# A decoder layer on eight cores: mixed inputs for the first chunk, its gate in two parts, and ten one-row matmuls at the start

## The chip, the cores and the metric

The kernel runs on the 8 cores of one Trainium2 chip. Each core takes 4 of the 32 sequences and shares nothing with the others. The metric is the device time in microseconds of the slowest core.

## What is computed

One decoder layer over 128 tokens of width 256: a recurrent attention (a WKV scan), a gated recurrence over the context, and a feed-forward part with quantised weights. This change touches the first two.

```python
# attention: xx is the token before x (zero for the first one)
xk = x * mix_k + xx * (1 - mix_k)        # the same for v and r
k, v, r = xk @ W_key.T, xv @ W_value.T, sigmoid(xr @ W_receptance.T)
# per token: a running maximum o, two running sums p and q, y = (A p + B v) / (A q + B)
x = x + (r * y) @ W_output.T
# recurrence, per token t, with q = layernorm(x) and k = v = ctx
r = decay * r + k_t * v_t
inp = (q_t * r) @ Wi.T + bi
gate = sigmoid(inp @ Wg.T + bg)
state = tanh((gate * state + (1 - gate) * inp) @ A.T + inp @ Bm.T)
```

## The kernel before, in words

Tokens are cut into four chunks of 32 steps; a chunk holds 32 steps x 4 sequences = 128 tokens. Only the last line of the recurrence needs the state of the step before. Its 127 steps run one after the other as a loop between TensorE (12 small matmuls, lines 1142 and 1147), ScalarE (one tanh, line 569) and VectorE (lines 759 and 763). Everything else is done a chunk at a time. What chunks 1 to 3 need is put by hand into the steps of the chunk before, by tables of (step offset, function); the work of the first chunk cannot be hidden there and stands in the list `start` of each engine, ahead of step 0. `run` issues `start`, then the steps with what the tables hang on them, then `end`. Each engine works in the order of its list, so an instruction that waits holds up all behind it.

The first chunk goes: statistics and normalisation of x (`stats1`, `rstd` on GpSimd line 463, `norm1`); two transposes (`norm1_T`, line 1153); key, value and receptance (`kvr`, line 1184). The token mix is folded into the weights there: each of wk, wv, wr is scaled twice, into `w_now` by the share and into `w_before` by one minus it, on ScalarE (`mix_weights_now`, line 576), VectorE (line 897) and GpSimd (line 499), and each product is made of both, 16 instructions for one of the three. Then the WKV scans on VectorE (lines 906 to 938) with exponentials on ScalarE, the output product (`att_out`, line 1166), the second normalisation (`stats2`, `norm2`), `retained` (line 959), `inp_mm` and `gate_mm` (line 1160), their evacuations on ScalarE (lines 633 and 641), `gated_inp` (line 382) and `preactivation` (line 1234), which leaves both products of the recurrence that do not need the state in the bank in which the steps add theirs.

`keep_warm` (line 1121) multiplies zeros of f16 into a spare bank. It fills the places where TensorE would wait, and each step up to 1400 columns (`BUSY`), counted by a table `columns`. On ScalarE `start` also holds eight sums over the gate weights of the feed-forward part (line 650), ahead of the second chunk's `evac_k` and the first chunk's `evac_inp`; their data come by the fourteenth load of the SyncE queue.

Of the kernel before, what the change touches and what calls it, by code (L numbers as in the profile page):

```python
# [21 lines left out]
ALU = mybir.AluOpType  # L22
# [4 lines left out]
BATCH, T, D = 32, 128, 256  # L27
# [38 lines left out]
SETS = sorted({s.set for s in CHUNKS})  # L66

# [80 lines left out]
def decoder_layer(nc, x_d, ctx_d, cols_d, wk_d, wv_d, wr_d, wo_d, wi_d, wg_d, a_d, bm_d, wx_d,  # L148
                  bo_d, gate_d, up_d, down_d, out_d):
    with ExitStack() as ctx:  # L150
# [27 lines left out]
        unmix = sb("unmix", [P, 3, H])  # L178
        a32, an, ab = (sb(n, [P, H, D]) for n in ("a32", "an", "ab"))
# [18 lines left out]
        def step_tile(name, s):  # L198
# [5 lines left out]
            for n in ("kseg", "vseg", "oseg", "aseg", "bseg", "bvseg", "pseg", "qseg"))  # L204
# [15 lines left out]
                          for n, w in (("st", 6), ("mv", 2), ("ve", 1), ("rs", 1)))  # L220
# [39 lines left out]
        s_st, s_mv, s_ve, s_rs, s_xn = ([sem(f"{n}{k}") for k in range(3)]  # L260
                                        for n in ("s_st", "s_mv", "s_ve", "s_rs", "s_xn"))

        pe_xnT, s_xnT, s_unmix = sems("pe_xnT", "s_xnT", "s_unmix")
        s_w_now, s_w_before = ([sem(f"{n}_{i}") for i in "kvr"] for n in ("s_w_now", "s_w_before"))
# [48 lines left out]
        def kvr_bank(s, i):  # L313

            return (ps_a, ps_f, ps_gu[0])[i] if s.c == 0 else ps_a
# [6 lines left out]
        def spare_bank(g):  # L322

            return ps_rec[1 - CHUNKS[[s.end > g for s in CHUNKS].index(True)].p]

        def hidden_bank(s, u):

            return (*ps_gu, ps_a, ps_x)[u] if s is LAST else ps_gu[u % 2]

# [3 lines left out]
        def quarter_bank(q):  # L333

            return (*ps_gu, ps_a, ps_rec[LAST.p])[q][:, 0:NK // QUARTERS * LAST.n]
# [6 lines left out]


# [4 lines left out]
        def difference(eng, s, m):  # L348
# [5 lines left out]
            eng.tensor_tensor(hb(dif[m][s.set][:]), a, b, ALU.subtract).then_inc(s_dif[m], 1)  # L354

# [11 lines left out]
        def normalise(eng, s, k, src, dst):  # L367
            n = s.n
            wait(eng, s_rs[k], s.c + 1)
# [9 lines left out]
        def gated_inp(eng, s):  # L379
            wait(eng, s_tau, s.c + 1)  # L380
            w = slice(0, s.n)
            eng.tensor_tensor(ginp[s.p][:, :, w], tau[s.p][:, :, w], inp[s.p][:, :, w], ALU.mult).then_inc(s_ginp, 1)

        def centre3(eng, s):

            wait(eng, s_mv[2], s.c + 1)
# [7 lines left out]
        def _(sp):  # L394
# [9 lines left out]
            weight("wv", wv, wv_d)  # L404
            weight("wr", wr, wr_d)
            load_x(CHUNKS[1])
# [21 lines left out]
        def _(pool):  # L428
# [30 lines left out]
            def rstd(s, k):  # L459

                n = s.n
                wait(pool, s_mv[k], s.c + 1)
                pool.tensor_tensor(ve[k][s.p][0:n], mv[k][s.p][0:n, 1:2], eps[0:n], ALU.add).then_inc(s_ve[k], 1)  # L463
                wait(pool, s_ve[k], s.c + 1)
                pool.tensor_tensor(rs[k][s.p][0:n], ve[k][s.p][0:n], nhalf[0:n], ALU.pow).then_inc(s_rs[k], 1)
# [35 lines left out]

            def carry(s, t_from, t_to, ready, done):
# [6 lines left out]

            def weigh(s):  # L510
                wait(pool, s_exp, 3 * s.c + 2)
                wait(pool, s_kvr[1], s.c + 1)
                pool.tensor_tensor(hb(bvseg[s.set][:, :, :, 1:s.seg]), hb(bseg[s.set][:, :, :, 1:s.seg]),
                                   hb(vseg[s.set][:, :, :, 1:s.seg]), ALU.mult).then_inc(s_bv, 1)
# [13 lines left out]
            def ternary(m, j):  # L528
# [13 lines left out]
                (-28, on_pool(difference), 2), (-25, weigh), (-25, denominator), (-21, on_pool(numerator)),  # L542
# [12 lines left out]
        def _(act):  # L555
# [4 lines left out]
            def step(s, g):  # L560
# [8 lines left out]
                act.activation(state, halves(ps_rec[s.p], s)[:, :, k * B:(k + 1) * B], ACT.Tanh,  # L569
# [18 lines left out]

            def evac_norm(s):
                wait(act, pe_xnT, s.c + 1)  # L590
# [20 lines left out]
            def exp_decay(s):  # L611
                if s.c == 0:
                    act.wait_ge(s_wdec, 1)
                wait(act, s_dif[0], s.c + 1)
# [807 lines left out]
```

## Time and profile before

| | |
|---|---|
| median of 3 runs | 172.67 us (172.61 to 173.52) |
| the profiled execution | 172.56 us |
| its span, slowest core (core 2) | 170.7 us |
| spans of all cores | 169.4 to 170.7 us |
| busy on core 2: PE, DVE, ACT, POOL | 155.0, 125.0, 81.8, 54.7 us |
| step 0's tanh on core 2 | at 30.23 us |

Times in the profile count from the first instruction of the core's span; 1.9 us of the execution lie outside it. PE is TensorE, PEld its weight loads, DVE VectorE, ACT ScalarE, POOL GpSimd, SP SyncE. L569 is line 569 of the kernel before. A matrix product of 32-bit floats stands in the trace as two instructions, each with a weight load of its own.

### The profile page before, as it was taken

How to read it: one execution, taken by the hardware profiler on the slowest of the kernel's cores; microseconds unless marked ns; L12 is line 12 of the kernel's file. 1: busy time of each engine (PE TensorE's matmuls, PEld its weight loads, DVE VectorE, ACT ScalarE, POOL GpSimd, SP SyncE). 2: the span in 40 equal slices, each digit the busy share in tenths (PEclk: the TensorE clock that was granted, in tenths of full speed). 3: DMA queues.
4: the chain of work that ended last, by engine and by line, in shares of the span. 5: the costliest groups of instructions: out<-in, count | busy, mean ns of one | idle time of the engine just before them, and what ended most of it. 6: DMA issues, size and time to landing. Idle time of an engine off the chain costs nothing.

```text
span 170.7 us, 5741 instructions; the slowest of 8 cores (169.4 to 170.7 us)
## 1 busy us (share of the span) xinstructions
PE 155.0 (91%) x2269; PEld 121.7 (71%) x2269; DVE 125.0 (73%) x532; ACT 81.8 (48%) x294; POOL 54.7 (32%) x136
## 2 busy tenths in 40 slices
PE   0498967999999998999999999999999999999883
PEld 0397736678689987887999799668985676556442
DVE  4637865789897588999996899696765457654493
ACT  3406902577266777654533854322462433147241
POOL 4152520622434649754173743230203100000300
PEclk9999999999999999999999999999999999999999
DMA  4999970000000000000000000000000000000000
GB/s 52 276 311 335 342 255 4 2 4 0 6 0 4 2 4 4 0 4 2 4 0 6 4 0 4 31 4 0 6 0 4 6 4 31 0 6 17 14 4 31
DMA packets 3339, 7.59 MB, mean 44 GB/s; under 512 B 496, under 2 KB 1648, under 8 KB 2928
## 3 DMA queue, kind: packets, MB, share of 16 engines
q1 hardware_dynamic: 3312, 7.22, 13.8%
q8 instruction: 18, 0.29, 0.7%
q14 instruction: 9, 0.07, 0.2%
HBM read 6.69 MB, written 0.52 MB: 42 GB/s over the span
## 4 chain that ended last, share of the span: by engine, by line
PE 69%; DVE 17%; ACT 5%; issue 4%; DMA 3%; SPq 0%; POOL 0%; DVEq 0%; ACTq 0%
PE ps_rec L1121 18%; PE ps_rec L1142 14%; PE ps_a L1184 9%; PE ps_rec L1147 8%; PE ps_x L1160 4%; PE ps_rec L1234 4%; DMA wk<-in_wk 3%; PE ps_gu L1276 2%; PE ps_f L1166 2%; DVE gs_hi L759 2%; PE ps_f L1184 2%; PE ps_x L1316 2%; DVE gs_lo L763 1%; PE ps_x L1166 1%; DVE rec L938 1%
## 5 line engine op out<-in xcount | busy, mean ns | idle before, releaser
L1121 PE MATMUL ps_rec<-warm 128*128 128x512 f16 (+2 forms) x237 | 65.0, 346 | 0.0
L569 ACT ACTIVATE ps_ring<-ps_rec 128x8 f32<-128x8 f32 x127 | 20.6, 162 | 61.1 <-PE ps_rec L1147 57.6
L1142 PEld LDWEIGHTS ps_rec<-gs_hi,a_hi 128*128 128x128 f16 x508 | 31.7, 96 | 19.7 <-DVE gs_hi L759 16.1
L1142 PE MATMUL ps_rec<-gs_hi,a_hi 128*128 128x4 f16 x508 | 42.8, 169 | 1.6 <-DVE gs_hi L759 1.3
L1142 PE MATMUL ps_rec<-gs_hi,a_lo 128*128 128x4 f16 x508 | 41.4, 167 | 0.0
L759 DVE SCALAR_TENSOR_TENSOR gs_hi<-tau,ps_ring 128x8 f16<-128x8 f32 x127 | 21.2, 167 | 21.9 <-ACT ps_ring L569 20.6
L1142 PEld LDWEIGHTS ps_rec<-gs_hi,a_lo 128*128 128x128 f16 x508 | 32.8, 97 | 0.1
L1147 PE MATMUL ps_rec<-gs_lo,a_hi 128*128 128x4 f16 x508 | 32.7, 169 | 0.0
L763 DVE TENSOR_TENSOR_SCAN gs_lo<-ps_ring,gs_hi 128x24 f16<-128x24 f32 x127 | 26.2, 207 | 4.3
L1121 PEld LDWEIGHTS ps_rec<-warm 128*128 128x128 f16 x237 | 20.3, 96 | 7.6
L1147 PEld LDWEIGHTS ps_rec<-gs_lo,a_hi 128*128 128x128 f16 x508 | 21.2, 97 | 0.0
L1184 PE MATMUL ps_a<-xnT,w_now 128*128 128x128 f32 x80 | 13.4, 293 | 2.2 <-ACT xnT L591 2.2
L658 ACT ACTIVATE w_in<-w_in,magic,w_rec 128x256 f32<-128x256 f32 x24 | 14.2, 590 | 0.0
L1184 PEld LDWEIGHTS ps_a<-xnT,w_now 128*128 128x128 f32 x80 | 11.9, 204 | 3.0 <-ACT w_now L576 1.9
L1184 PE MATMUL ps_a<-xnT,w_before 128*128 128x128 f32 x80 | 13.0, 288 | 0.0
L532 POOL TENSOR_SCALAR w_q<-w_in 128x256 bf16<-128x256 f32 x24 | 9.5, 404 | 9.5 <-DVE w_in L872 9.4
L1184 PEld LDWEIGHTS ps_a<-xnT,w_before 128*128 128x128 f32 x80 | 12.1, 204 | 0.0
L463 POOL TENSOR_TENSOR ve<-mv,eps 128x1 f32<-128x1 f32 x12 | 3.0, 249 | 20.5 <-DVE mv L878 20.5
L486 POOL TENSOR_SCALAR dq<-hmax,w 128x1 f32<-128x1 f32 x4 | 1.1, 266 | 24.0 <-DVE hmax L1048 24.0
L1276 PE MATMUL ps_gu<-w_q,xqT 128*128 128x256 bf16 x56 | 8.2, 272 | 0.1
L938 DVE RECIPROCAL rec<-den 128x32 f32<-128x32 f32 (+2 forms) x13 | 8.1, 624 | 0.0
L650 ACT ACTIVATE w_abs<-w_in 128x256 f32<-128x256 f32 x19 | 7.7, 406 | 0.0
(189 smaller groups left out, 273.8 us busy)
## 6 DMA issues: line engine op xcount, KB each, us to landing
w_in<-in_gate SPq DMA_DIRECT2D x1, 1024.0 KB, 10.0
w_in<-in_up SPq DMA_DIRECT2D x1, 1024.0 KB, 12.5
w_in<-in_down SPq DMA_DIRECT2D x1, 1024.0 KB, 14.7
xin<-in_x SPq DMA_DIRECT2D x4, 128.0 KB, 9.8
cin<-in_ctx SPq DMA_DIRECT2D x1, 512.0 KB, 6.9
out<-ot SPq DMA_DIRECT2D x4, 128.0 KB, 1.7
wk<-in_wk SPq DMA_DIRECT2D x1, 256.0 KB, 4.4
wv<-in_wv SPq DMA_DIRECT2D x1, 256.0 KB, 5.0
```

The lines of the kernel that those rows point to most:

```text
L532: pool.tensor_scalar(w_q[:, m, w], w_in[:, m, w], -MAGIC, 1.0, ALU.add, ALU.mult).then_inc(s_wq, 1)
L569: act.activation(state, halves(ps_rec[s.p], s)[:, :, k * B:(k + 1) * B], ACT.Tanh, scale=1.0 / PRE_SCALE).then_inc(s_state, 1)
L650: act.activation(w_abs[k % 2][:], w_in[:, m, j * WP:(j + 1) * WP], ACT.Abs, accum_out=w_sum[:, m, j:j + 1])\
L658: act.activation(w, w, ACT.Identity, scale=w_rec[:, m:m + 1], bias=magic[:, 0:1]).then_inc(s_wround, 1)
L759: dve.scalar_tensor_tensor(out=gs_hi[q][:, :, :, 2], in0=tau[s.p][:, :, k * B:(k + 1) * B].rearrange("p h b -> p b h"), scalar=1.0, in1=tr ...
L763: dve.tensor_tensor_scan(gs_lo[q].rearrange("p b h i -> p (b h i)"), triples(g, 1).rearrange("p b h i -> p (b h i)"), gs_hi[q].rearrange(" ...
L938: dve.reciprocal(flat(rec[s.set])[:, w], flat(den[s.set])[:, w])\
L1121: pe.matmul(spare[:, 0:w], warm[:, 0:P], warm[:, 0:w], start=not add, stop=True, skip_group_check=add)
L1142: pe.matmul(out(m), w[:, k2, m * P:(m + 1) * P], gs_hi[q][:, :, k2, 2], start=False, stop=False, skip_group_check=True)
L1147: last = pe.matmul(out(m), a_hi[:, k2, m * P:(m + 1) * P], gs_lo[q][:, :, k2, 2], start=False, stop=(k2 == H - 1), skip_group_check=True)
L1184: last = pe.matmul(kvr_bank(s, i)[:, m * s.n:(m + 1) * s.n], w[:, k, m * P:(m + 1) * P], xnT[:, k, a:a + s.n], start=(not before and k == ...
L1276: last = pe.matmul(hidden_bank(s, u)[0:s.n, UW * m:UW * (m + 1)], xqT[s.p][:, k, 0:s.n], w_q[:, m, k * INNER + UW * u:k * INNER + UW * (u ...
```

## The change

For the first chunk alone the inputs are mixed in place of the weights: ScalarE takes the transposed x out of PSUM once plainly and three times scaled by the share (`evac_first`, `scaled_first`), VectorE adds the token before times one minus the share (`mixed_first`), and `first_kvr` multiplies the raw weights by that, 8 instructions for one of k, v, r instead of 16. The mixed weights are still made for the other chunks, but later and elsewhere: `w_before` of wk and wv on GpSimd, those of wv and wr behind GpSimd's work for the first chunk. The retention table, the second chunk's `norm1` and the product of exponential and v change engines (`retention_decay` and `norm1` to GpSimd, `weighted` to VectorE). The decay's bias moves from ScalarE into `decay_difference` on VectorE. The second chunk's x is loaded ahead of wr.

From `retained` on, the first chunk is done in two parts of 16 steps. Part 0 runs ahead of step 0. Of part 1, `inp_part`, its evacuation and half of the gate's product do as well; the other half (step 0), both products of `preactivation` (steps 1, 3 and 4), the gate's tanh (step 0) and `gated_inp` (step 2) are hung on the first steps. The two parts accumulate in the two banks `ps_rec`. The weights of the recurrence are prepared between other instructions instead of in a row.

TensorE issues nine matmuls of 512 columns on one row of zeros as soon as the zeros are written, and a tenth behind the first transposes. Semaphores of the normalisations are merged, with the same waits.

```diff
+EARLY = 16
             weight("wv", wv, wv_d)
+            load_x(CHUNKS[1])
             weight("wr", wr, wr_d)
-            load_x(CHUNKS[1])
...
+            def scaled_first(i, h):
+                act.activation(x_now[:, i, h], first_xnT(h), ACT.Copy, scale=cols[:, 2 + i, h:h + 1])\
+                    .then_inc(s_x_now, 1)
...
+            def mixed_first(i):
+                dve.wait_ge(s_unmix, 1)
+                for h in range(H):
+                    dve.wait_ge(s_xnT, h + 1)
+                    dve.wait_ge(s_x_now, H * i + h + 1)
+                    dve.scalar_tensor_tensor(out=x_mix[:, i, h], in0=xnT[:, h, 0:FIRST.n], scalar=unmix[:, i, h:h + 1],
+                                             in1=x_now[:, i, h], op0=ALU.mult, op1=ALU.add).then_inc(s_x_mix, 1)
...
+            def first_kvr(i):
+                pe.wait_ge(ld_w[("wk", "wv", "wr")[i]], 16)
+                for k in range(H):
+                    pe.wait_ge(s_x_mix, H * i + k + 1)
+                    for m in range(H):
+                        last = pe.matmul(halves(kvr_bank(FIRST, i), FIRST)[:, m],
+                                         (wk, wv, wr)[i][:, k, m * P:(m + 1) * P], x_mix[:, i, k],
+                                         start=(k == 0 and m == 0), stop=(k == H - 1), skip_group_check=True)
...
+            def project_part(dst, w, src, part, m, start=None):
+                t = part_tokens(part)
+                for k in range(H):
+                    last = pe.matmul(halves(dst, FIRST)[:, m, t], w[:, k, m * P:(m + 1) * P], src[FIRST.p][:, k, t],
...
@@ block.gpsimd
             run(None, start=[
-                (rstd, FIRST, 0), (mix_weights_r, True), (mix_weights_r, False), (rstd, SECOND, 0),
-                (weigh, FIRST), (numerator, pool, FIRST), (gate_y, FIRST),
+                (rstd, FIRST, 0), (retention_decay,), (mix_weights_before, 0), (rstd, SECOND, 0), (norm1, pool, SECOND),
+                (numerator, pool, FIRST), (gate_y, FIRST),
...
+                (mix_weights_before, 1), (mix_weights_r, True), (mix_weights_r, False),
...
@@ block.scalar
             run(step, start=[
-                (mix_weights_now, 0), (evac_norm, FIRST), (mix_weights_now, 1), (evac_k, FIRST),
-                (exp_decay, FIRST), (evac_v, FIRST), (exp_key, FIRST), (exp_bonus, FIRST), (denominator, FIRST),
-                (evac_norm, SECOND), (evac_r, FIRST), (one_more, FIRST), (square_ctx, FIRST),
+                (evac_first, 0), (evac_first, 1), (scaled_first, 1, 0), (scaled_first, 1, 1), (scaled_first, 2, 0),
+                (scaled_first, 2, 1), (mix_weights_now, 0), (evac_k, FIRST), (mix_weights_now, 1),
+                (exp_key, FIRST), (exp_decay, FIRST), (exp_bonus, FIRST), (evac_v, FIRST), (evac_norm, SECOND),
+                (denominator, FIRST), (evac_r, FIRST), (one_more, FIRST), (square_ctx, FIRST),
             ] + [(weight_sum, *mj) for mj in SUM_START] + [
-                (evac_k, SECOND), (evac_inp, FIRST), (evac_gate, FIRST),
+                (evac_k, SECOND), (evac_inp, FIRST, 0), (evac_inp, FIRST, 1), (evac_gate, FIRST, 0),
...
@@ block.vector
             run(step, start=[
-                (stats1, FIRST), (unmixed,), (norm1, dve, FIRST), (mix_weights_before, 0), (constants,),
-                (mix_weights_before, 1), (retention_decay,), (stats1, SECOND), (scan_max, FIRST),
-                (difference, dve, FIRST, 0), (difference, dve, FIRST, 1), (difference, dve, FIRST, 2),
-                (norm1, dve, SECOND), (scan_q, FIRST), (bonus_q, FIRST), (scan_p, FIRST), (bonus_p, FIRST),
-                (reciprocal, FIRST, 0), (quotient, dve, FIRST), (retention, FIRST), (residual1, FIRST),
-                (stats2, FIRST), (norm2, dve, FIRST), (retained, FIRST), (recurrence_weights, 0),
-                (recurrence_weights, 1), (recurrence_weights, 2), (recurrence_weights, 3), (gated_inp, dve, FIRST),
+                (stats1, FIRST), (unmixed,), (norm1, dve, FIRST), (constants,), (mixed_first, 0), (mixed_first, 1),
+                (stats1, SECOND), (mixed_first, 2), (scan_max, FIRST), (difference, dve, FIRST, 1),
+                (decay_difference, FIRST), (difference, dve, FIRST, 2), (scan_q, FIRST), (bonus_q, FIRST),
+                (weighted, dve, FIRST), (scan_p, FIRST), (bonus_p, FIRST), (reciprocal, FIRST, 0),
+                (quotient, dve, FIRST), (retention, FIRST), (recurrence_weights, 0), (residual1, FIRST),
+                (stats2, FIRST), (recurrence_weights, 1), (norm2, dve, FIRST), (recurrence_weights, 2),
+                (retained, FIRST, 0), (retained, FIRST, 1), (recurrence_weights, 3), (gated_inp, dve, FIRST, 0),
...
@@ block.tensor
+            keep_warm(9 * WARM_N, rows=1)
...
+            rest = [(0, gate_part, 1, 1), (1, preactivation_part, 1, False, 0), (1, preactivation_part, 1, False, 1),
+                    (3, preactivation_part, 1, True, 0), (4, preactivation_part, 1, True, 1),
...
-            run(step, start=[(norm1_T, FIRST)]
-                + all_kvr(FIRST, 0) + all_kvr(FIRST, 1) + all_kvr(FIRST, 2)
-                + [(norm1_T, SECOND), (keep_warm, 2 * WARM_N)] + all_kvr(SECOND, 0)
-                + [(keep_warm, 4 * WARM_N), (att_out, FIRST, 0), (att_out, FIRST, 1),
-                (keep_warm, 6 * WARM_N), (norm2_T, FIRST), (keep_warm, 2 * WARM_N), (inp_mm, FIRST, 0),
-                (inp_mm, FIRST, 1), (keep_warm, WARM_N), (gate_mm, FIRST, 0), (gate_mm, FIRST, 1),
...
+            run(step, start=[(norm1_T, FIRST), (keep_warm, WARM_N, ps_rec[1], False, 1)]
+                + [(first_kvr, 0), (first_kvr, 1), (first_kvr, 2), (norm1_T, SECOND), (keep_warm, 4 * WARM_N)]
+                + all_kvr(SECOND, 0)
+                + [(keep_warm, 8 * WARM_N), (att_out, FIRST, 0), (att_out, FIRST, 1),
+                (keep_warm, 6 * WARM_N), (norm2_T, FIRST), (keep_warm, WARM_N), (inp_part, 0), (inp_part, 1), (gate_part, 0, 0),
+                (gate_part, 0, 1), (preactivation_part, 0, False, 0), (preactivation_part, 0, False, 1),
+                (gate_part, 1, 0), (preactivation_part, 0, True, 0), (preactivation_part, 0, True, 1),
```

## Rows read from the trace of the kernel before

**Rows 1.** Part 1 of the profile's page: busy time, share, instructions.

```profile
PE 155.0 (91%) x2269; PEld 121.7 (71%) x2269; DVE 125.0 (73%) x532; ACT 81.8 (48%) x294; POOL 54.7 (32%) x136
```

**Rows 2.** The chain that ended last, first 34 us: start us, us, what.

```profile
7.42 3.75 PE ps_a L1184 x16
11.17 2.86 PE ps_f L1184 x16
...
19.99 1.06 PE ps_x L1166 x4
...
21.07 0.43 DVE x L950
...
24.05 0.60 DVE ret L959
...
29.03 1.16 PE ps_rec L1234 x8
```

**Rows 3.** Timeline, PE: start us, us, line, tile, count [idle before].

```profile
5.18 0.66 PE L1153 MATMUL ps_a<-ident,xn 128*128 128x128 f32 x2 [5.18 <-DVE xn L370]
...
9.26 1.06 PE L1184 MATMUL ps_a<-xnT,w_now 128*128 128x128 f32 x4
10.11 1.06 PE L1184 MATMUL ps_a<-xnT,w_before 128*128 128x128 f32 x4
...
14.30 0.61 PE L1184 MATMUL ps_gu<-xnT,w_before 128*128 128x128 f32 x4
14.75 0.61 PE L1184 MATMUL ps_gu<-xnT,w_now 128*128 128x128 f32 x4
...
23.57 0.44 PE L1153 MATMUL ps_x<-ident,xn 128*128 128x128 f32 x2 [1.25 <-DVE xn L370]
...
24.79 1.13 PE L1160 MATMUL ps_x<-ret,wi 128*128 128x128 f32 x8 [0.34 <-DVE ret L959]
...
32.01 0.75 PE L1121 MATMUL ps_rec<-warm 128*128 128x512 f16 x3
```

**Rows 4.** A matmul of few columns in f32: timeline, then the tile w_tot (ns minimum/median/maximum).

```profile
44.02 0.36 PE L1254 MATMUL ps_gu<-w_tot,ones 128*128 128x2 f32 x2
L1254 PE MATMUL ps_gu<-w_tot,ones x4: 250/250/251, 44.0 to 47.4; 128*128 128x2 f32 x2, 128*128 128x1 f32 x2
```

**Rows 5.** Timeline, ACT, the same columns.

```profile
6.10 0.91 ACT L576 ACTIVATE w_now<-wk,cols 128x256 f32<-128x256 f32 x2 [2.69 <-DMA wk<-in_wk]
...
17.95 0.40 ACT L650 ACTIVATE w_abs<-w_in 128x256 f32<-128x256 f32 x1
...
21.15 0.36 ACT L596 ACTIVATE kseg<-ps_a 128x256 f32<-128x256 f32 x1
25.95 0.63 ACT L633 ACTIVATE inp<-ps_x,cols 128x128 f32<-128x128 f32 x2 [4.45 <-PE ps_x L1160]
...
30.23 0.16 ACT L569 ACTIVATE ps_ring<-ps_rec 128x8 f32<-128x8 f32 x1 [1.71 <-PE ps_rec L1234]
```

**Rows 6.** Timeline, DVE, the same columns.

```profile
8.62 0.43 DVE L876 BATCH_NORM_STATS2 st<-xin 128x6 f32<-128x256 f32 x1 [0.23 <-DMA xin<-in_x]
...
11.69 0.71 DVE L906 TENSOR_TENSOR_SCAN oseg<-dec_seg,kseg 128x264 f32<-128x264 f32 x1 [2.42 <-ACT kseg L596]
...
14.78 0.71 DVE L912 TENSOR_TENSOR_SCAN qseg<-aseg,bseg 128x264 f32<-128x264 f32 x1 [0.93 <-ACT bseg L622]
...
16.95 0.42 DVE L930 SCALAR_TENSOR_TENSOR fp<-ratio,pseg 128x256 f32<-128x256 f32 x1
...
19.14 0.65 DVE L364 TENSOR_TENSOR yT<-numg,rec 128x256 f32<-128x256 f32 x1
...
33.66 0.98 DVE L823 TENSOR_TENSOR_SCAN rseg<-ret_dec,cseg 128x264 f32<-128x264 f32 x1
```

**Rows 7.** Timeline, POOL: the same product beside VectorE's scan, and alone.

```profile
14.82 1.19 POOL L513 TENSOR_TENSOR bvseg<-bseg,vseg 128x256 f32<-128x256 f32 x1 [3.89 <-ACT bseg L622]
...
37.53 0.73 POOL L513 TENSOR_TENSOR bvseg<-bseg,vseg 128x256 f32<-128x256 f32 x1 [3.44 <-ACT vseg L600]
```

More of the change, by code:

```diff
@@ L907, in scan_max, with decay_difference @@
                                        ALU.add, ALU.max).then_inc(s_o, 1)
+            def decay_difference(s):
+                dve.wait_ge(s_wdec, 1)
+                wait(dve, s_o, s.c + 1)
+                for h in range(H):
+                    last = dve.scalar_tensor_tensor(out=dif[0][s.set][:, h], in0=oseg[s.set][:, h, :, 0:s.steps],
+                                                    scalar=wdec[:, h:h + 1], in1=oseg[s.set][:, h, :, 1:s.seg],
+                                                    op0=ALU.add, op1=ALU.subtract)
+                last.then_inc(s_dif[0], 1)
             def scan_q(s):
@@ L1203, in norm2_T, with inp_part, gate_part, preactivation_part @@
                 transposes(ps_x, xn2[s.p], s).then_inc(pe_xn2T, 1)
+            def project_part(dst, w, src, part, m, start=None):
+                t = part_tokens(part)
+                for k in range(H):
+                    last = pe.matmul(halves(dst, FIRST)[:, m, t], w[:, k, m * P:(m + 1) * P], src[FIRST.p][:, k, t],
+                                     start=(k == 0) if start is None else start and k == 0, stop=start is None and k == H - 1,
+                                     skip_group_check=start is not None)
+                return last
+            def inp_part(part):
+                if part == 0:
+                    pe.wait_ge(ld_w["wi"], 16)
+                pe.wait_ge(s_ret, part + 1)
+                for m in range(H):
+                    last = project_part(part_bank(part), wi, ret, part, m)
+                last.then_inc(pe_inp, 1)
+            def gate_part(part, m):
+                if part == 0:
+                    pe.wait_ge(ld_w["wg"], 16)
+                pe.wait_ge(s_inp, part + 1)
+                last = project_part(part_bank(part), wg, inp, part, m)
+                if m == H - 1:
+                    last.then_inc(pe_gate, 1)
+            def preactivation_part(part, gated, m):
+                if gated:
+                    pe.wait_ge(s_ginp, part + 1)
+                else:
+                    pe.wait_ge(s_prep, 1)
+                w, src = ((ab, inp), (an, ginp))[gated]
+                last = project_part(recurrence_bank(FIRST, part * EARLY), w, src, part, m, start=not gated and m == 0)
+                if part == 0 and gated and m == H - 1:
+                    last.then_inc(pe_rec, 1)
             def inp_mm(s, m):
                 if m == 0:
-                    if s.c == 0:
-                        pe.wait_ge(ld_w["wi"], 16)
-                    wait(pe, s_ret, s.c + 1)
+                    wait(pe, s_ret, in_parts(s))
                 last = project(ps_x, wi, ret[s.p], s, m)
```

191 lines of the change are left out of this document (109 added, 82 removed).

## The prediction, made before the changed kernel was run

> **What bounds the kernel now.** I read the page first: TensorE is busy 91% of the span [rows 1], but with zeros in good part, so this says little. The chain that ended last is of more use. From step 0 on it is the recurrence, 127 steps, and the change alters nothing in a step but what hangs on steps 0 to 4. Ahead of step 0, whose tanh starts at 30.23 us [rows 5], the chain is the first chunk's serial work, and each microsecond taken out of it is one off the end. It has three stretches. Up to 11.69 it is the key product: 16 instructions in 3.75 us, the 16 of the value in 2.86 [rows 2]. From 11.69 to yT at 19.79 it is VectorE's scans with ScalarE's exponentials [rows 6]. From the output product at 19.99 it goes through x at 21.07 and `retained` at 24.05 to the last `preactivation` at 29.03 [rows 2].
>
> Of TensorE's clock the rows show two levels, though the granted clock is printed as full throughout: four f32 instructions start 0.85 us after four others at 9.26 and 10.11, and 0.45 us after at 14.30 and 14.75 [rows 3], which is 0.21 and 0.11 us for one. The first is the pace of 1.2 GHz, the second that of 2.4. The engine had only done two transposes before the key product.
>
> **Up to the first scan.** The transposes start at 5.18 [rows 3], as soon as VectorE has normalised x. GpSimd's retention table now runs beside that normalisation. The trace has no such pair; the nearest is GpSimd's product of 1.19 us beside a VectorE scan, 0.73 alone [rows 7]. So the cost lies between 0 and 0.46; I take 0.25, the middle. The first transpose is out some 0.45 later (half the pair and its tail), at 5.9. ScalarE then makes eight 128x128 conversions. A pair of them from PSUM takes 0.63 with its tail [rows 5], so one costs 0.25 or so, and eight 2.0. The mixed key weights follow (0.91), then the evacuation of k (0.36) [rows 5]: 5.9 + 2.0 + 0.9 + 0.4, and 0.1 to the scan, is 9.3. Does TensorE come later than that? Its operand needs two conversions and one half-wide VectorE operation (0.3, estimated from 0.42 for the full width [rows 6]), so the halves are there at 6.8 and 7.3. Eight instructions behind them end near 8.0 at the high pace and 8.8 at the low one. Both are no later than ScalarE's 8.8, so **the ten matmuls decide almost nothing here**: ScalarE's queue does. The scan starts 2.4 earlier than at 11.69.
>
> One wait is new on VectorE: the second chunk's statistics stand ahead of the last mixed input and the scan, and wait for a DMA. Its x landed at 8.6 [rows 6]. It is now one load of 256 KB earlier; I take it at 7.7, which costs nothing. If it stays at 8.6, statistics and mixing (0.6 and 0.6) end at 9.8, and the scan and all behind it are 0.5 to 0.9 late.
>
> **From the scan to yT.** Before, 3.1 from the first scan to that of q [rows 6], because value product and exponentials came late. Now: scan 0.75, one difference 0.33, the decay in two halves 0.55, its exponential 0.4, handovers 0.1, together 2.15. That is 0.95 more, 3.35 in all. From there to the end of yT it was 5.0 (14.78 to 19.79) [rows 6]; VectorE gets the product with v (0.35 where the chain also waited a little for GpSimd), so 5.2, and yT ends at 16.65, 3.15 earlier. TensorE's second key product and its matmuls of zeros don't hold it up: from the evacuation of the second chunk's transposes, behind v at 12.4, 16 x 0.11 and eight of 512 columns at 0.21 end near 16.1.
>
> **Output product to `retained`.** `att_out` takes 1.06 [rows 2] and ends at 17.85. VectorE meanwhile does the retention scan (0.7, like q's) and a 128x512 preparation of the weights (0.7, twice the width of a 0.42 operation [rows 6]), and comes to the residual at 17.95: 3.1 early. From there to `retained` it was 2.98 [rows 2]; the further preparations fit into waits for GpSimd and TensorE. But GpSimd's three weight mixes fall into this window, beside VectorE's `norm2` and the preparation ahead of `retained`. By the same rows as above 0 to 0.46; I take 0.2. Half of `retained` is done 0.25 sooner than the whole, so its end comes at 21.5, 3.15 earlier.
>
> The Trainium skill, "SBUF — State Buffer", section "Who interferes with whom", says that a GpSimd instruction and a VectorE one with two SBUF inputs take turns whole, the second to start being blocked. In rows 7 the product grew by 0.46 and not by the whole scan. By the rule each of the two places could cost one GpSimd instruction, nearer 0.5, and the sum would be some 0.5 worse.
>
> **The gate in two parts.** Here the price of a matmul with 64 columns decides, and the trace of before has none. The nearest above is 128 columns: 0.11 each (eight in 1.13 with the tail [rows 3]). The nearest below is the f32 product of 2 columns: two instructions of 0.25 end 0.36 after the first began, so they too are 0.11 apart [rows 4]. At two columns nothing is left but the weight load, so the load sets 0.11, and 64 columns, between two forms of the same price, cost 0.11 as well. The other end of the bound is half, 0.056. **So the parts halve the columns and not the time**, and TensorE does twice the instructions. From the first half of `retained` it has in its queue 8 for inp of part 0, 8 for part 1, 8 for the gate, 8 for B, 4 for half the other gate, 8 for A: 44 x 0.11 = 4.85, with 0.35 of start and tail 5.2. Each evacuation (0.5 for a pair of half the columns) is done before the queue comes to what needs it. Before it was 5.6 (24.65 to 30.23). So 0.4, in all 3.55: step 0 at 26.7.
>
> ScalarE has a floor here: the sums over the gate weights can't start before 17.95, when their load is there, and `evac_k` behind them ends at 21.5 [rows 5]. The first `evac_inp` is wanted at 22.7, so the floor is 1.2 away.
>
> **What the first steps give back.** A step has room for 1400 columns of filling, 0.58 at 2.4 GHz (three of 512 last 0.75 with the tail [rows 3]). The table counts a part's product of four instructions as 512 columns, 0.21; by the above they take 0.45. Step 0: 0.45 and 0.37 of zeros, 0.2 over. Step 1: 0.9 and 0.16, 0.45 over. Step 3: 0.45 and four f32 of the second chunk, 0.3 over. Step 4 the same, but there VectorE's retention scan of 0.98 [rows 6] already lengthens the step by about as much, so nothing. Step 2's extra VectorE product is under 0.05. Sum 0.95.
>
> **Sum.** -2.4 - 0.95 + 0.2 = -3.15 at yT; -3.15 at `retained`; -0.4; +0.95: **-2.6**. The profiled execution took 172.56 (170.7 of span), 0.1 under the median of 172.67, so 170.0.
>
> **The rivals.**
> *Half the columns, half the time.* The Trainium skill, "TensorE: Matmul & The Clock Gate", section "Back-to-back issue gap", gives the spacing of single matmuls as columns over clock; by that the parts would do what they seem to. As a mechanism here: at 0.056 the stretch from `retained` is bound by the handovers between TensorE and ScalarE and takes 3.6 in place of 5.2, and the first steps fit: 1.6 and 0.95 more, 167.4. Against it stand the 2 columns of rows 4; for it, that they are only a pair. Chance 0.13.
> *One row of zeros doesn't raise the clock.* No row has a matmul of fewer than 128 rows. Then the first products run at 0.21, the second chunk's transposes come after 11.7, and with them its key product; if the clock is up by then, 0.1 to 0.3 is lost, if not, up to 2. 170.1 to 172.0, say 170.9. Chance 0.14. The same kernel with the clock up is the forecast, so this is also the case in which part of the change doesn't do what it says.
> *The x of the second chunk lands late, or GpSimd blocks VectorE more often.* 0.9: 170.9. Chance 0.14.
> *The clock falls.* The parts feed TensorE instructions with half the columns and rather more pauses. If the pace goes to 0.21 in this stretch, 44 instructions lose 4.4, step 0 comes at 31.1, later than before, and the first steps are over their room by at least the 0.95: 172.56 + 0.9 + 0.95 = 174.4 or more. It decides from 26 of them on (2.6 over 0.1). Against it: before, a pause of 1.25 us ahead of the transposes at 23.57 was followed by the high pace [rows 3], and the longest one now, ahead of the same transposes, is 1.3 to 1.4. Chance 0.07.
>
> **How the numbers follow.** The forecast has 0.52 and its own spread of about 0.8 to each side from the two 0.46 and the slowest core, which need not be core 2 again. The range takes in half the time for half the columns and most of the late clock: 167.4 to 171.7. A measurement can tell 0.5%, 0.86 us, from no change. Faster than 171.8: 0.50 + 0.13 + 0.11 + 0.12 = 0.86; within: 0.08; slower: the falling clock and a little, 0.06.
>
> **What would show it.** Step 0's tanh near 26.7; the first scan at 9.3, held up by ScalarE's queue and not by TensorE; yT's end near 16.65; f32 instructions of 64 columns 0.11 apart; steps 1 and 3 longer than the ones around them by 0.45 and 0.3. The forecast is wrong if these instructions are 0.056 apart, if the scan waits for the second chunk's x, or if the pace of the first key product is 0.21 and the second's too.

## The result and the profile after

The changed kernel takes 180.43 us (180.21 to 180.58), the kernel before beside it 172.65: a ratio of 1.043, with a 95% interval of 1.038 to 1.049. It is **slower**, where 170.0 was forecast. The spans of the cores in the profiled execution (180.41 us) already say how.

```profile
core 0: 178.5 us, clock 0.933
core 1: 168.6 us, clock 0.999
...
core 6: 168.8 us, clock 1.000
core 7: 177.2 us, clock 0.941
```

Six cores need 168.5 to 168.8 us, close to the forecast span of 168.1. Two need 8.4 to 10 us more at a lower granted clock, and the slowest core is the time. In five executions 2 to 8 cores did so, not the same ones each time. The page, which shows core 0, answers to [rows 1]; under it are its row of the granted clock, and stretches of core 0 (busy time of PE, PEld, DVE, ACT, POOL; then the granted clock, DMA share, GB/s).

```profile
PE 168.8 (95%) x2286; PEld 132.4 (74%) x2286; DVE 125.7 (70%) x535; ACT 83.9 (47%) x304; POOL 59.1 (33%) x142
...
PEclk9999955555899999999999999999999999999999
```
```profile
20.00:22.00 2.00, 0.65 (x3) 0.27 (x3) 1.55 (x5) 1.54 (x8) 2.00 (x5) 1.00 1.04 371
22.00:24.00 2.00, 1.89 (x10) 1.92 (x11) 0.94 (x2) 0.08 (x1) 2.00 (x4) 0.58 0.86 295
24.00:26.00 2.00, 2.00 (x11) 2.00 (x11) 0.00 (x0) 0.81 (x4) 0.20 (x1) 0.50 0.30 100
...
44.00:46.00 2.00, 2.00 (x27) 1.22 (x26) 0.72 (x4) 0.88 (x4) 0.98 (x2) 0.50 0.00 0
46.00:48.00 2.00, 2.00 (x43) 1.94 (x39) 1.46 (x7) 1.16 (x6) 0.13 (x1) 0.95 0.01 4
```

From 22.3 to 46.2 us core 0 has half the clock, 1.2 GHz, and full clock, 2.4 GHz, from 12.1 to 22.3 and after 46.2. Up to 12.1 the column prints 1.00 although the pace is that of 1.2 GHz, 0.21 us for an f32 instruction. TensorE of core 0 (start us, us, line, tile, count, idle before), where [rows 3] stood before:

```profile
10.61 1.75 PE L1251 MATMUL ps_gu<-x_mix,wr 128*128 128x128 f32 x8
...
18.18 1.46 PE L1187 MATMUL ps_rec<-warm 128*128 128x512 f16 x6
21.12 0.44 PE L1220 MATMUL ps_x<-ident,xn 128*128 128x128 f32 x2 [1.48 <-DVE xn L403]
21.39 0.38 PE L1187 MATMUL ps_rec<-warm 128*128 128x512 f16 x1
22.11 1.76 PE L1292 MATMUL ps_f<-ret,wi 128*128 128x64 f32 x8 [0.34 <-DVE ret L1025]
23.67 1.92 PE L1292 MATMUL ps_x<-ret,wi 128*128 128x64 f32 x8
...
29.64 1.91 PE L1292 MATMUL ps_rec<-ginp,an 128*128 128x64 f32 x8
```

and of core 1, which kept the clock:

```profile
6.94 2.04 PE L1251 MATMUL ps_x<-x_mix,wk 128*128 128x128 f32 x8 [0.54 <-DVE x_mix L952]
...
10.48 1.39 PE L1251 MATMUL ps_gu<-x_mix,wr 128*128 128x128 f32 x8
...
13.13 0.68 PE L1267 MATMUL ps_a<-xnT,w_now 128*128 128x128 f32 x4 [0.17 <-ACT xnT L649]
...
21.05 0.44 PE L1220 MATMUL ps_x<-ident,xn 128*128 128x128 f32 x2 [1.48 <-DVE xn L403]
21.32 0.38 PE L1187 MATMUL ps_rec<-warm 128*128 128x512 f16 x1
22.05 1.07 PE L1292 MATMUL ps_f<-ret,wi 128*128 128x64 f32 x8 [0.34 <-DVE ret L1025]
22.96 1.06 PE L1292 MATMUL ps_x<-ret,wi 128*128 128x64 f32 x8
```

At the second transposes the cores are 0.07 us apart. Then the same products take 1.92 on core 0 and 1.06 on core 1. Step 0's tanh starts at 31.59 on core 0 and 27.18 on core 1: 4.4 lost. Step 8's starts at 46.28 and 36.27: another 5.6, lost in steps whose zeros and products run at half pace. Together 10.0, where the spans differ by 9.9. On both cores TensorE idles 1.48 us ahead of the second transposes, where it was 1.25 before, with one matmul of zeros behind them, where there were two.

Core 1 ahead of that, ScalarE, VectorE and GpSimd:

```profile
9.02 0.39 ACT L654 ACTIVATE kseg<-ps_x 128x256 f32<-128x256 f32 x1 [0.48 <-PE ps_x L1251]
...
27.18 0.16 ACT L616 ACTIVATE ps_ring<-ps_rec 128x8 f32<-128x8 f32 x1 [1.71 <-PE ps_rec L1292]
```
```profile
4.60 0.46 DVE L403 TENSOR_SCALAR xn<-xin,mv,rs 128x256 f32<-128x256 f32 x1 [0.88 <-POOL rs L498]
...
9.51 0.71 DVE L961 TENSOR_TENSOR_SCAN oseg<-dec_seg,kseg 128x264 f32<-128x264 f32 x1 [0.31 <-ACT kseg L654]
...
16.41 0.62 DVE L397 TENSOR_TENSOR yT<-numg,rec 128x256 f32<-128x256 f32 x1
```
```profile
4.55 1.49 POOL L541 TENSOR_SCALAR ret_dec<-ret_dec,cols 128x128 f32<-128x128 f32 x2
```

The first scan starts at 9.51 (11.69 in [rows 6]) and yT ends at 17.03 (19.79).

Which cores fall goes with when the clock first rose on them. In the trace's record of the granted clock it rose at 12.1 us on core 0 and 12.8 on core 7, the two that fell, and between 11.2 and 11.8 on the other six. The product for wr shows it: 1.75 on core 0, at the low pace nearly to its end, and 1.39 on core 1. Eight of the profiled executions, this one and seven of those below, have cores that fall from 22 us on. All 20 such cores had risen at 12.0 us or later or at 10.3 or earlier, and none of the 36 that rose in between fell. No run sets the moment of the rise on purpose, so this is seen and not explained.

### The profile page after: what moved, and what is told of

Its sections match the earlier page's. It is cut to its first block, busy times and chain, and to the rows that moved or that the text cites. A ratio compares the mean times of both kernels' runs of the same rounds, so it can differ in the third digit from the quotient of the medians.

```text
span 178.5 us, 5807 instructions; the slowest of 8 cores (168.5 to 178.5 us)
## 1 busy us (share of the span) xinstructions
PE 168.8 (95%) x2286; PEld 132.4 (74%) x2286; DVE 125.7 (70%) x535; ACT 83.9 (47%) x304; POOL 59.1 (33%) x142
## 4 chain that ended last, share of the span: by engine, by line
PE 72%; DVE 18%; issue 4%; ACT 3%; POOL 1%; DVEq 0%; ACTq 0%; POOLq 0%
PE ps_rec L1187 19%; PE ps_rec L1209 13%; PE ps_rec L1214 8%; PE ps_a L1267 7%; PE ps_rec L1292 4%; PE ps_rec L1347 3%; PE ps_x L1227 3%; PE ps_gu L1388 2%; DVE rec L1003 2%; PE ps_f L1233 2%; PE ps_f L1292 2%; PE ps_x L1292 2%; DVE gs_hi L822 2%; PE ps_x L1428 1%; PE ps_x L1233 1%
## 5 line engine op out<-in xcount | busy, mean ns | idle before, releaser
L1187 PE MATMUL ps_rec<-warm 128*128 128x376 f16 (+3 forms) x246 | 71.1, 367 | 1.2 <-DVE warm L805 1.2
L1209 PEld LDWEIGHTS ps_rec<-gs_hi,a_hi 128*128 128x128 f16 x508 | 32.6, 97 | 18.7 <-DVE gs_hi L822 15.4
L1187 PEld LDWEIGHTS ps_rec<-warm 128*128 128x128 f16 (+1 forms) x246 | 22.0, 100 | 11.8 <-issue 2.8
L1267 PE MATMUL ps_a<-xnT,w_now 128*128 128x128 f32 x72 | 12.0, 293 | 0.0
L1267 PE MATMUL ps_a<-xnT,w_before 128*128 128x128 f32 x72 | 11.9, 291 | 0.0
L1267 PEld LDWEIGHTS ps_a<-xnT,w_now 128*128 128x128 f32 x72 | 10.9, 206 | 0.2 <-issue 0.2
L1267 PEld LDWEIGHTS ps_a<-xnT,w_before 128*128 128x128 f32 x72 | 11.0, 205 | 0.0
## 6 DMA issues: line engine op xcount, KB each, us to landing
w_in<-in_gate SPq DMA_DIRECT2D x1, 1024.0 KB, 10.4
```

What stands on the lines that cost most here:

```text
L1187: pe.matmul(spare[:, 0:w], warm[0:rows, 0:P], warm[0:rows, 0:w], start=not add, stop=True, skip_group_check=add)
L1209: pe.matmul(out(m), w[:, k2, m * P:(m + 1) * P], gs_hi[q][:, :, k2, 2], start=False, stop=False, skip_group_check=True)
L1267: last = pe.matmul(kvr_bank(s, i)[:, m * s.n:(m + 1) * s.n], w[:, k, m * P:(m + 1) * P], xnT[:, k, a:a + s.n], start=(not before and k == ...
```

## The experiments

Ratios are to the kernel before, run in the same job on the same chip (172.4 to 172.9 us).

**What makes the clock fall: is it the pause?** The pause is the 1.48 us that TensorE idles ahead of the second transposes; a core falls when its granted clock goes to 0.5 behind them. `e1_fill_pause` fills the pause.

```diff
-                (keep_warm, 6 * WARM_N), (norm2_T, FIRST), (keep_warm, WARM_N), (inp_part, 0), ...
+                (keep_warm, 11 * WARM_N), (norm2_T, FIRST), (keep_warm, WARM_N), (inp_part, 0), ...
```

> The changed kernel with eleven matmuls of zeros in place of six ahead of the first chunk's second transposes, so that TensorE pauses some 0.4 us there and not 1.48; nothing else differs. Theory P (the pause): the clock falls on some cores because of this pause and the little work right behind it. Then no core falls: granted clock 1.0 on all, spans 168.5 to 168.9, time 170.4 to 170.8. Theory Q (the parts): it falls because the 64-column matmuls keep TensorE half idle. Then 2 to 8 cores still fall, spans 177 to 178.7, time about 180.4.

170.82 us, ratio 0.989 (0.987 to 0.991): 1.1% faster than before. In four executions no core falls; the spans are 168.4 to 169.1. On core 2:

```profile
18.43 2.54 PE L1187 MATMUL ps_rec<-warm 128*128 128x512 f16 x11
21.37 0.44 PE L1220 MATMUL ps_x<-ident,xn 128*128 128x128 f32 x2 [0.40 <-DVE xn L403]
21.64 0.38 PE L1187 MATMUL ps_rec<-warm 128*128 128x512 f16 x1
22.37 1.08 PE L1292 MATMUL ps_f<-ret,wi 128*128 128x64 f32 x8 [0.34 <-DVE ret L1025]
```

Five matmuls of zeros that TensorE had time for are worth 9.6 us.

**The parts.** `e2_one_part` keeps the pause and undoes the two parts: `EARLY = 32`, one `inp_part`, `gate_part` and `preactivation_part` with all 32 steps, nothing hung on the first steps.

> The changed kernel with the first chunk from the retention product on undivided again (128 columns, one bank, nothing of it in the first steps); mixed inputs, reordered lists, ten one-row matmuls and the pause of about 1.5 us stay. Theory P: cores still fall, near 22 to 23 us, and take 173 to 179 in span. Theory Q: no core falls; step 0 comes 0.4 to 0.6 later than on the undisturbed cores of the changed kernel, the first steps are not lengthened (0.95 back): spans 168.0 to 168.6, time 169.9 to 170.5.

173.02 us, ratio 1.001 (0.999 to 1.004). Cores still fall, 2 to 4 in each execution, but lose 2.4 us (170.8 beside 168.4). On core 0 the clock falls at 23.3 and is back at 30.1:

```profile
21.23 0.45 PE L1219 MATMUL ps_x<-ident,xn 128*128 128x128 f32 x2 [1.48 <-DVE xn L402]
21.51 0.38 PE L1186 MATMUL ps_rec<-warm 128*128 128x512 f16 x1
22.46 1.24 PE L1291 MATMUL ps_f<-ret,wi 128*128 128x128 f32 x8 [0.57 <-DVE ret L1024]
24.51 2.04 PE L1291 MATMUL ps_f<-inp,wg 128*128 128x128 f32 x8 [0.81 <-ACT inp L692]
```

So the parts aren't needed for a fall. With them the clock stays low for 20 us (core 7 of the changed kernel) or 24 (core 0) in place of 7. Whether they make a fall easier is taken up again below.

**The ten matmuls at the start.** `e3_no_ten` leaves them out; `e4_full_rows_fill` has them on 128 rows, with the pause filled.

```diff
-            keep_warm(9 * WARM_N, rows=1)
-            run(step, start=[(norm1_T, FIRST), (keep_warm, WARM_N, ps_rec[1], False, 1)]
+            run(step, start=[(norm1_T, FIRST)]
```

> The changed kernel without the ten one-row matmuls. If one row of zeros does nothing for the clock: the key product runs at 0.21 us an instruction as in the changed kernel, the high pace comes at 11 to 13 us as there, some cores fall near 22 to 23 us, time about 180. If it does part of the work: the high pace comes later than 13, and the second chunk's key product runs at 0.21 as well, yT and step 0 later by 0.5 to 2.

> The changed kernel with the ten matmuls on all 128 rows of zeros instead of one, and with the eleven matmuls of zeros ahead of the second transposes. If the number of rows is what kept the clock low: the pace is 0.11 us an instruction from the key product on, k is taken out of PSUM by ScalarE's queue at 8.5 and not at 9.15, and step 0 comes 0.5 to 0.7 earlier than with the filled pause alone: time 169.7 to 170.2. If rows don't matter: 0.21 up to 11 to 13 us, and the time of the filled pause alone.

Without them 180.45 us (180.43 with): nothing. On 128 rows 170.69, ratio 0.988 (0.986 to 0.991), not told apart from `e1_fill_pause`. But the first key product now runs at the high pace on five of the eight cores, here on core 3, against 2.04 above:

```profile
7.30 1.13 PE L1251 MATMUL ps_x<-x_mix,wk 128*128 128x128 f32 x8 [0.91 <-DVE x_mix L952]
```

So zeros on 128 rows can raise the clock ahead of the product, and zeros on one row did so on no core, with 4 us of them in either kernel. It doesn't hold everywhere: on core 2 the product takes 2.04, and on cores 5 and 7 (2.04 and 1.75) the clock had risen and was at 0.50 again from 8.1 to 10.8 us. On core 3 it gains little: k is evacuated at 8.57, when ScalarE's own queue comes to it, and the scan starts at 9.30, behind VectorE's mixed input.

**Is it the length of the pause?** `e5_before_pause` is the kernel before with five matmuls of zeros for six; `e6_seven` and `e15_nine` are the changed kernel with seven and nine.

> The kernel before, with five matmuls of zeros ahead of the second transposes in place of six, so that TensorE idles 1.46 to 1.48 us there, as in the changed kernel, in place of 1.25. Theory 'the length of the pause makes the clock fall': on some cores the granted clock falls to 0.5 behind the transposes, as in the changed kernel undivided, and as there comes back after about 7 us; a core that falls takes some 2.3 us more, so about 175 us. Rival 'the pause is only half of it; the single matmul of zeros and the changed work behind it decide': the old kernel has two matmuls of zeros behind the transposes and full products, no core falls, and the time stays at 172.7 (172.3 to 173.2).

> The changed kernel with seven matmuls of zeros ahead of the second transposes in place of six: a pause of 1.27 us, that of the kernel before. Theory 'the limit lies between 1.25 and 1.48 us': no core falls, 170.8 us, as with eleven. Rival 'with products of 64 columns behind it the limit is lower': some cores still fall to 0.5 from 22 or 23 us on, about 180 us.

> The changed kernel with nine matmuls of zeros ahead of the second transposes: a pause of 0.84 us. Seven (1.27) still fell, eleven (0.40) held. Theory 'idle time and narrow products add up, so the less pause the fewer cores fall': no core or few, 170.8. Rival 'any wait of TensorE ahead of products of 64 columns is enough': 178 or more.

The kernel before, with a pause of 1.46: 173.00 us, ratio 1.003 (1.001 to 1.004). Up to four cores now fall in an execution, for a shorter time than the changed kernel does at this place (3.4 us on core 0). There the product for inp starts at the low pace, and the next one ends at the high pace:

```profile
23.97 1.91 PE L1160 MATMUL ps_x<-ret,wi 128*128 128x128 f32 x8 [0.34 <-DVE ret L959]
26.68 1.54 PE L1160 MATMUL ps_x<-inp,wg 128*128 128x128 f32 x8 [0.38 <-ACT inp L633]
```

The changed kernel with seven falls at a pause of 1.27 too, on 2 to 4 cores: 180.40 us. With nine, at 0.84, none to 3 fall in five of six executions: 178.93, and 170.99 in the one in which none did. In the sixth (187.46) two cores are at the 0.942 of such a fall and four more at 0.81 to 0.86. Both theories on the pause's length alone are wrong: the kernel before holds at 1.25, the changed one falls at 0.84.

**The idle time behind the pause.** `e9_one_part_seven` is undivided with seven ahead; `e14_zeros_as_before` has besides two behind the transposes and one behind inp, as the kernel before. `e13_three_behind` is the changed kernel with three behind the transposes.

```diff
-                (keep_warm, 7 * WARM_N), (norm2_T, FIRST), (keep_warm, WARM_N), (inp_part, 0), (gate_part, 0, 0),
+                (keep_warm, 7 * WARM_N), (norm2_T, FIRST), (keep_warm, 2 * WARM_N), (inp_part, 0), (keep_warm, WARM_N), (gate_part, 0, 0),
```

> The changed kernel undivided from the retained state on, with seven matmuls of zeros ahead of the second transposes: a pause of 1.27 us, at which the kernel in two parts still fell. Theory 'pause and products of 64 columns together make it fall': undivided, with the pause of the kernel before, no core falls, 170.3 us, as with eleven. Rival 'something else of the changed kernel ahead of the pause does': cores fall as with six, 172.5 to 173 us.

> The changed kernel undivided with seven matmuls of zeros ahead of the second transposes (pause 1.27 us), and behind them two, and one behind the product for inp, as the kernel before has them. So its idle times from the output product on are those of the kernel before (1.25, 0.34, 0.59). Theory 'the idle time of the whole stretch decides': no core falls any more, 170.3 us, against 172.7 with one behind the transposes and none behind inp. Rival 'something ahead of the pause that the kernel before does not have': still 172.5 to 173.

> The changed kernel with its six matmuls of zeros and its pause of 1.48 us, but with three matmuls of zeros behind the second transposes in place of one, which fill the 0.34 us until the retained state is there. Theory 'what counts is all the idle time of the stretch together with the products of 64 columns, not the one pause': fewer cores fall, or the same ones later; as the pause itself stays, at best 171 us, if not 180. Rival 'the pause decides by itself': 180, as the changed kernel.

`e9_one_part_seven`: 172.72 us, ratio 1.001, and 2 to 4 cores fall, against the theory on the parts that it was to confirm. `e14_zeros_as_before`: 171.42, ratio 0.992 (0.990 to 0.995); in the traced execution no core falls, and the lowest mean clock in the others is 0.993, where a fall of 7 us leaves 0.98. That it isn't 170.3 comes from a core or two at 169.0 to 169.7, the others at 168.1 to 168.8. In the traced execution the last store was issued on core 7 only 0.2 us later than on core 2 (166.34 and 166.14), though its span is 1.3 longer. The two stretches, first core 2 of the one that falls, then core 7 of the one that holds:

```profile
21.33 0.44 PE L1219 MATMUL ps_x<-ident,xn 128*128 128x128 f32 x2 [1.26 <-DVE xn L402]
21.60 0.38 PE L1186 MATMUL ps_rec<-warm 128*128 128x512 f16 x1
22.55 1.43 PE L1291 MATMUL ps_f<-ret,wi 128*128 128x128 f32 x8 [0.56 <-DVE ret L1024]
24.78 2.05 PE L1291 MATMUL ps_f<-inp,wg 128*128 128x128 f32 x8 [0.81 <-ACT inp L692]
```
```profile
21.38 0.44 PE L1219 MATMUL ps_x<-ident,xn 128*128 128x128 f32 x2 [1.26 <-DVE xn L402]
21.65 0.59 PE L1186 MATMUL ps_rec<-warm 128*128 128x512 f16 x2
22.59 1.13 PE L1291 MATMUL ps_f<-ret,wi 128*128 128x128 f32 x8 [0.35 <-DVE ret L1024]
23.56 0.38 PE L1186 MATMUL ps_rec<-warm 128*128 128x512 f16 x1
24.53 1.13 PE L1291 MATMUL ps_f<-inp,wg 128*128 128x128 f32 x8 [0.59 <-ACT inp L692]
```

The pause is the same 1.26, so it isn't the pause alone. On the two cores that fell in the trace of `e9_one_part_seven` the clock went down at 22.3 and 23.2 us. The matmul of zeros behind inp would come later (23.56) and can't have been what was missing there; the one behind the transposes can. So, undivided, a pause of 1.26 is borne with 0.35 idle behind the transposes and not with 0.56.

In parts less idle time is enough. `e6_seven` has the idle times of the kernel before ahead of inp (1.25 and 0.34), and falls, here on core 1:

```profile
21.07 0.44 PE L1220 MATMUL ps_x<-ident,xn 128*128 128x128 f32 x2 [1.26 <-DVE xn L403]
22.06 1.08 PE L1292 MATMUL ps_f<-ret,wi 128*128 128x64 f32 x8 [0.34 <-DVE ret L1025]
22.97 1.25 PE L1292 MATMUL ps_x<-ret,wi 128*128 128x64 f32 x8
24.02 1.91 PE L1292 MATMUL ps_f<-inp,wg 128*128 128x64 f32 x8
```

`e13_three_behind` leaves 1.48 and nothing behind: 179.03 us, with none to 2 cores falling instead of 2 to 8. `e15_nine` leaves 0.84 and 0.34. Both idle less there than the kernel before, with 1.25 and 0.34, and still fall. So the parts count for the fall as well as the idle time; that it is the 64 columns in them is likely and not shown apart.

**Why it stays low.** `e8_zeros_between` keeps the pause of 1.48 and puts two matmuls of 512 columns ahead of, and two behind, part 0's product with B. `e12_spread_pause` keeps it and hangs part 1's products on steps 0, 1, 2, 7 and 12.

> The changed kernel with its pause of 1.48 us kept, and four matmuls of zeros with 512 columns put between the products of 64 columns (two ahead of and two behind the first part's product with B). Theory 'the products of 64 columns keep the clock low': the cores still fall at 22 to 23 us, but are back at 1.00 before 33, in place of 43.6 to 46; they lose some 4 to 5 us in place of 9, about 175 us. Rival 'once fallen in this kernel it stays low until the steps have run a while, whatever is put between': low until 44 or later, 181 us, since the zeros cost 0.85 to 1.7 of their own. If no core falls: 171.6.

> As two before, but with the changed kernel's pause of 1.48 us (six matmuls of zeros). Cores fall at 22 to 23 us. Theory 'the second part's products crowded into steps 0 to 4 are what keeps the clock low': they are back after about 7 us, as undivided, and the time is 172 to 173. Rival 'the products of 64 columns ahead of step 0 are enough': low until 40 or later, 178 or more.

181.36 us, 3 to 7 cores falling: of 29 that fell 24 stayed low as long as without the zeros, 5 have the mean clock of 0.98 that about 7 us at half the clock leave. With the products spread 176.3 us; the low stretch is 14 to 17 us, here on core 6, which loses 6 us:

```profile
22.00:24.00 2.00, 2.00 (x12) 2.00 (x12) 0.75 (x2) 0.41 (x2) 2.00 (x4) 0.57 0.89 303
...
36.00:38.00 2.00, 2.00 (x21) 1.94 (x20) 1.35 (x5) 1.27 (x7) 0.00 (x0) 0.50 0.00 0
38.00:40.00 2.00, 2.00 (x33) 1.93 (x32) 1.64 (x6) 0.99 (x4) 0.00 (x0) 0.66 0.03 8
```

Neither theory holds by itself: undivided 7 us, in parts and spread 14 to 17, in parts as written 20 to 24. The parts prolong it wherever part 1 hangs, though the page calls TensorE fully busy all the while; that this is due to the 64 columns is not shown. What exactly brings the clock back stays open.

**What the parts are worth with the clock held.** `e7_fill_one_part` is undivided with eleven; `e10_spread` has parts, eleven, and part 1's products spread.

```diff
-            rest = [(0, gate_part, 1, 1), (1, preactivation_part, 1, False, 0), (1, preactivation_part, 1, False, 1),
-                    (3, preactivation_part, 1, True, 0), (4, preactivation_part, 1, True, 1),
+            rest = [(0, gate_part, 1, 1), (1, preactivation_part, 1, False, 0), (2, preactivation_part, 1, False, 1),
+                    (7, preactivation_part, 1, True, 0), (12, preactivation_part, 1, True, 1),
...
-                       ... gate_part: 2 * H * P, preactivation_part: 2 * H * P,
+                       ... gate_part: 4 * H * P, preactivation_part: 4 * H * P,
```

> The changed kernel without the two parts (undivided from the retained state on) and with eleven matmuls of zeros, so that the clock holds. Measures what the two parts are worth by themselves. By the reading that an f32 product of 64 columns costs as much as one of 128: the parts bring 0.4 us ahead of step 0 and cost 0.95 in the first steps, so undivided is faster than in parts (170.82) by 0.5: 170.3. Rival 'the parts do gain what they were meant to, half of each hand-over': undivided is slower than in parts, by up to 1: 171.8.

> The changed kernel with eleven matmuls of zeros, the second part's five products hung on steps 0, 1, 2, 7 and 12, one each where no other product stands, and counted at 1024 columns in place of 512. Theory 'a product of four f32 instructions with 64 columns takes 0.45 us of a step's 0.58, so the first steps were over their room by 0.95': the 0.9 that the steps lost is back, 169.9 us (169.7 to 170.1). Rival 'the steps are lengthened by the evacuations and the products on ScalarE and VectorE': 170.8, as with eleven alone.

Undivided 170.30 (0.987, 0.984 to 0.989), in parts 170.82 (0.989, 0.987 to 0.991), in parts and spread 170.00 (0.984, 0.981 to 0.988). The three ran on different chips and their intervals touch or overlap, so what tells them apart is the time between steps. Step 5's tanh comes 5.08 us after step 0's undivided, 6.05 in parts (`e1_fill_pause`), 5.14 spread. From the second transposes to step 0's tanh it is 6.66 undivided and 6.13 in parts. So as written the parts lose 0.97 in the first steps and gain 0.5 ahead of step 0.

**On top of that, more at the start.** `e11_spread_full_rows` adds 128 rows to `e10_spread`; `e16_early_zeros`, and again `e18_early_zeros_again`, three more such matmuls behind the first transposes; `e17_early_one_row` has those four on one row.

> As the one before, and with the ten first matmuls of zeros on all 128 rows in place of one. On 128 rows alone the first key product ran at the high pace and step 0 came 0.2 to 0.4 earlier, with ScalarE's and VectorE's queues behind it. So 169.6 us (169.3 to 169.9) if the two gains add up; 169.9 if some core loses the early clock again and sets the end.

> The spread second part, eleven matmuls of zeros, the ten first ones on 128 rows, and three more behind the first transposes, so that TensorE does not idle 0.65 us ahead of the first key product. Theory 'the cores that lost the early clock there set the end in half the runs (spans of 168.1 beside 167.0)': 169.3 in every run. Rival 'the spread of the cores comes from elsewhere': 169.7, as without.

> As the version with three more zeros behind the first transposes, but these four on one row of zeros; the nine at the very beginning stay on 128 rows. One-row matmuls did not count for the clock so far. Theory 'the three full-row matmuls more are what brought the granted 0.81': no core is at 0.81, and the time is that without them, 169.7 us. Rival 'the 0.81 came with the chip and the hour': 0.81 on some cores here too, or on none in the next one.

> The version with three more full-row zeros behind the first transposes once more, beside the one-row form on the same chip. Theory 'the zeros bring the granted 0.81': again two or more cores at 0.81 from 11 us on in every run, 183 us. Rival 'it came with the chip and the hour': none, 169.3.

`e11_spread_full_rows`: 169.71 us, ratio 0.982 (0.979 to 0.986), profiled spans 166.9 to 167.4 against 167.8 to 168.1 for `e10_spread`, though the intervals overlap. The three more full-row matmuls gave 183.62 and 181.59: in all eleven executions 2 to 6 cores have a mean clock of 0.80 to 0.83. In the two that were profiled the clock is granted at 0.81 from 11.2 to 11.8 us on until 169.5 to 169.9, a little before the end; one core is at 0.50 for a while in between. With one row it is 2 of 4 (170.2 and 170.4 in the others), against the theory, which had none. It is 1 of 6 for `e11_spread_full_rows`, and 1 of 17 for the kernel before in the two jobs of these forms. Zeros on full rows at the start thus go with it, against the rival on chip and hour. That it takes the three more is not shown: beside the one-row form it is 4 of 4 against 2 of 4. By which mechanism isn't shown either. The best of those tried that keeps clear of it is `e10_spread`, 170.00.

## Why the prediction was wrong

**The step that failed** is the argument against *The clock falls*: "before, a pause of 1.25 us ahead of the transposes at 23.57 was followed by the high pace, and the longest one now, ahead of the same transposes, is 1.3 to 1.4." The pause measured 1.48, but that isn't the point: at 1.27 it falls as well, and at 0.84. A pause that was harmless in one stretch was taken as a limit for the pause. `e9_one_part_seven` and `e14_zeros_as_before` show one thing that it left out: of the two matmuls of zeros behind the transposes the change takes one away. With three put there `e13_three_behind` has none to 2 cores falling in place of 2 to 8. `e6_seven` and `e15_nine` show the other: in parts the clock falls at idle times that are borne undivided, and even 0.84 was too much on some cores. The sum costed what the change puts on the path; the zeros that it takes away, off the path, stood at nothing, and the parts' effect on the clock only in this rival, at 0.07.

The rival had the fall and its cost ahead of step 0 right: "44 instructions lose 4.4, step 0 comes at 31.1" came out as 4.4 and 31.59. But its "174.4 or more" counted only 0.95 for the first steps, though nothing spoke for the clock to come back at step 0. The steps at half the clock cost 5.6 more.

**The rest of the sum** can be read on the cores that kept the clock, and on `e1_fill_pause`. The span there is 168.6, 2.1 less than 170.7, where 2.6 was forecast.
- GpSimd's table beside the normalisation: 0.46 for the normalisation and 1.49 for two halves of the table; 0.25 was added to the path, and the transposes start at 5.21 (5.18 before), so nothing. The rule of the Trainium skill that was weighed there ("SBUF — State Buffer", "Who interferes with whom") is about VectorE instructions with two SBUF inputs. The normalisation reads one tensor, and it grew only from 0.41 to 0.46, so the rule isn't tested here.
- The scan: 9.51 for 9.3. ScalarE was free at 8.5 and waited 0.48 for TensorE. *One row of zeros doesn't raise the clock* came true (2.04 for eight), at the lower end of its price, since the clock was up when the second key product began at 13.13.
- The x of the second chunk was waited for 0.29, ahead of 8.01, and held up nothing: the scan waited longer, for k. yT ended at 17.03 for 16.65: 2.8 in place of 3.15 early.
- `retained`: inp starts at 22.05, 24.79 before, so 2.74 for 3.15; nothing more was lost there than at yT, where 0.2 had been allowed for GpSimd's weight mixes.
- The parts: 64 columns cost 0.11 like 128 (eight products start 0.89 after the eight before; 1.06 with the tail), as read from the 2 columns in [rows 4]. 5.13 from the first product to step 0, forecast 5.2. *Half the columns, half the time* is refuted.
- The first steps: 0.95 forecast, 0.98 measured (6.05 from step 0 to step 5, 5.07 before).

## What to carry to other kernels

Where TensorE runs on filler, cost every removed or moved filler matmul, also those far off the path, and look at all the idle time of the stretch, since a pause that the old kernel survived says nothing about it with less work behind, or with the work cut into narrower products. Look at the spans core by core before anything else: six cores had the forecast's time. A 32-bit product split into halves of 64 columns costs twice the instructions at the same price each, so split only where the hand-over gains more, and count the halves at their full price in the filling.

## What the runs showed of the hardware that was not expected

- Zeros on one row keep TensorE busy by the page and don't raise its clock ahead of the key product; the same zeros on 128 rows did on most cores: 2.04 against 1.13 for the same eight instructions, on five of eight.
- The clock can fall on some cores and not on others in the same program with the same pauses, not the same cores in each execution (2 to 8 of 8). It goes with when the clock had first risen: of the cores on which it rose between 10.4 and 11.9 us none of 36 fell, of the other 27 twenty did.
- Once at 1.2 GHz it can stay there for 20 to 24 us with TensorE shown fully busy, where undivided, with products of 128 columns, it was back after 7. The Trainium skill, "TensorE: Matmul & The Clock Gate", section "Why this matters for your kernels", asks only that there be no long idle gaps between bursts; here the longest gap of 0.84 to 1.48 us was enough, far below what it allows, and the measurement decides.
- Full-row matmuls of zeros in the first microseconds went with a granted 0.81 from some 11 us on nearly to the end, on 2 to 6 cores (all eleven executions with thirteen of them). The same page, section "Seeing it yourself", tells of a limiter at 13/16 for a whole die that zeros don't trip; here zeros went with it, ahead of the real products, and it took 2, 4 or 6 cores, not whole dies only.
